# Another order of evictions, exponentials and normalisations in the attention of the first chunks, and two weight loads without their wait

## The chip, the cores and the metric

The kernel runs on the 8 cores of one Trainium2 chip. Each core computes one sequence of the batch with the same program and its own data; nothing is exchanged between cores. The time is the device time of the slowest core in microseconds (us). Five engines of a core work beside each other, each through its own list of instructions in order: TensorE (PE), VectorE (DVE), ScalarE (ACT), GpSimd (POOL, which here only issues loads and stores) and SyncE (SP, which here only issues loads, stores and transposes by DMA). They meet at semaphores.

## What is computed

One layer: normalisation, linear attention with a rotary embedding and a causal state, projection, residual; then normalisation, a projection with the signs of a weight matrix, residual. Cut to what matters:

```python
def _phi(x): return jax.nn.elu(x) + 1.0

q, k, v = heads(x @ Wq.T), heads(x @ Wk.T), heads(x @ Wv.T)   # 16 heads of 64
q, k = _rope(q, k); q, k = _phi(q), _phi(k)
def step(carry, qkv):                     # over the 4096 positions
    K_sum, KV = K_sum + k_t, KV + k_t[..., :, None] * v_t[..., None, :]
    num = einsum('bhd,bhde->bhe', q_t, KV)
    den = maximum(einsum('bhd,bhd->bh', q_t, K_sum), EPS)
    return (K_sum, KV), num / den[..., None]
attn = Y @ Wo.T

x = x + attn(_layernorm(x))               # x: (8, 4096, 1024) f32
x = x + einsum('bsi,oi->bso', _layernorm(x), sign(weight))
```

## The kernel before

The 4096 positions of a core are cut into 32 chunks of 128. A chunk c goes through: normalisation 1 (moments on DVE, `ln_rstd` and `ln_first` on ACT), a transpose of the normalised chunk (lnAT), the projections q, k and v on PE, their evictions from PSUM on ACT (`evict_q`, `evict_k` into qk, `evict_v` into vaug), rope on DVE (`rope_products`, `rope_parts`), the exponential on ACT (`exponent`) and the sum of its parts on DVE (`feature`, which writes phi), transposes of phi into qT and kT, the scores on PE (`scores`), their eviction on ACT (`evict_A` into Asb) and the causal mask on DVE (`causal`), the sums from the state and from the chunk on PE (`from_state`, `from_chunk`), the division on DVE (`divide`), a transpose of the result (YT), the wo projection and the first residual; then normalisation 2 (`ln_second`), its transpose (lnBT), the wf projection with the signs of wf (`sign` on ACT) and the second residual. Between chunks `update` adds to the state in PSUM and `state`, `state_last` copy it out on ACT.

All of it is staged over several chunks, and the order of the work on every engine is written out by hand: lines 365 to 480 (PE), 761 to 816 (DVE), 966 to 1033 (ACT) and 1190 to 1202 (SP) hold the start-up with chunks 0 to 5, the loops `for i in ITER` hold iterations 6 to 31, and each engine has a tail behind. Chunks 0 to 3 are projected first, in slices of two eighths of a weight matrix as the weights come in (`first_slice`, with all chunks of a slice behind one wait for its load), q and k of these chunks go through exponentials of half the size (part 0 for q, part 1 for k), and their normalised chunks and the q and k of chunks 0 and 1 are transposed on PE (`transpose`, evicted by `t_evict` and `t_evict_all`), the others by DMA transposes that SP issues. PSUM has 8 banks; a projection may only start when the two banks that it writes were evicted, which is what most waits on PE are for.

POOL issues the weights in the order wq, wk, wv, wo, with some chunks of x between, in slices of 256 rows; the queue then holds x of chunk 6. The wf slices (lines 1112 to 1120) wait there for landed transposes of kT: slices 0 and 1 for that of chunk 2, slice 2 and x of chunk 7 for that of chunk 3, slice 3 and x of chunk 8 for that of chunk 4.

The waits of PE that the prediction speaks of are lines 395 (qT), 401 to 410 (kT and vaug), 412 to 418 (vaug, lnAT), 424 to 428 (Asb, qk, the mask), 430 to 432 (Asb), 436 to 440 (kT, qk), 447 (lnAT), 454 to 460 (the state, kT, qk), 472 to 480, and 518 (Asb) in the loop.

Of the kernel before, what the change touches and what calls it, by code (L numbers as in the profile page):

```python
# [66 lines left out]
def has(c):  # L67
    return 0 <= c < N


def build_program():
# [14 lines left out]
    with ExitStack() as es:  # L86
# [78 lines left out]
        def slotq(c):  # L165

            return 16 * (c // 2)
# [46 lines left out]
        def _(pe):  # L214
# [31 lines left out]
            def first_slice(w, name, a, chunks, done):  # L246

                pe.wait_ge(s_w[name][a], 16)
                for c in chunks:
                    for half in range(2):  # L250

                        if name == "wq" and a == 0:
                            pe.wait_ge(a_T, c + 1)
                            pe.wait_ge(v_T, c + 1)
                        elif name == "wk" and a == 0:
                            pe.wait_ge(a_q, qk_done(c, half))
                        elif name == "wv" and a == 0:
                            pe.wait_ge(a_k, qk_done(c, half))
                        for k in (2 * a, 2 * a + 1):
                            m = pe.matmul(bank(2 * c + half), ln1T[c][:, k, :],  # L260
                                          w[:, k * D + half * 512:k * D + half * 512 + 512],
                                          start=(k == 0), stop=(k == 7), skip_group_check=True)
                        if a == WS - 1:
                            m.then_inc(done, 1)
# [127 lines left out]
            first_slice(wk, "wk", 3, (0, 1), p_k)  # L392
            q_transpose(1)
            first_slice(wk, "wk", 3, (2,), p_k)
            pe.wait_ge(a_T, T_Q[1] + 1)
            proj_half(6, ln1T[3], wk, 0, p_k)
            first_slice(wv, "wv", 0, (0, 1, 2), p_v)
            proj_half(7, ln1T[3], wk, 1, p_k)
            for a in (1, 2):
                first_slice(wv, "wv", a, (0, 1, 2), p_v)  # L400
# [158 lines left out]
        def _(ve):  # L559
# [136 lines left out]
            def rope(c):  # L696
                rope_products(c)
                rope_parts(c)
# [29 lines left out]
            def t_evict(n, dst):  # L728

                ve.wait_ge(p_T, 2 * n + 2)  # L730
                src = bank(5) if n == 1 else kvb
                ve.tensor_copy(out=dst[:, 4:8, :],
                               in_=src.rearrange("p (k t) -> p k t", t=128)).then_inc(v_T, 1)
# [57 lines left out]
            rope_parts(2, 1)  # L791
            ln_bias(4, -1)
            rope_products(3, 1)
            feature(2, 1)
            rope_parts(3, 1)
            ln_moments(5, -1)
            t_evict(8, ln1T[0])
            ln_bias(5, -1)
            causal(0)
            feature(3, 1)  # L800
            divide(0)
            causal(1)
            rope(4)
            ln_moments(6, -1)
            divide(1)
            ln_bias(6, -1)
            causal(2)
            feature(4)
            rope_products(5)
            divide(2)  # L810
            rope_parts(5)
            residual1(0)
# [37 lines left out]
        def _(ac):  # L850
# [144 lines left out]
            evict_k(3, 6)  # L995
            ln_rstd(4, -1)
            t_evict_all(6, kT[0])
            exponent(2, 1)
            ln_first(4)
            evict_v(2, 4)  # L1000
            t_evict_all(7, kT[1])
            evict_v(0, 0)
            evict_v(1, 2)
            t_evict(8, ln1T[0])
            evict_v(3, 4)
            exponent(3, 1)
            ln_rstd(5, -1)
            evict_A(0)
            ln_first(5)
            evict_q(4, 4)  # L1010
            evict_A(1)
            state(1)
            evict_k(4, 0)
            state_last(1)
            evict_v(4, 4)
            evict_A(2)
            ln_rstd(6, -1)
            exponent(4)
            state(2)
            evict_q(5, 0)  # L1020
            state_last(2)
            evict_k(5, 2)
            ln_first(6)
            evict_A(3)
            state(3)
            state_last(3)
            sign(0)
            exponent(5)
            evict_v(5, 4)
            evict_A(4)  # L1030
            state(4)
            sign(1)
            state_last(4)

            for i in ITER:
                evict_q(i, 0 if i == I0 else 4)
                ln_rstd(i + 1, i - 6)
                if i == I0:
                    evict_k(i, 2)
                if has(i + 1):  # L1040
                    ln_first(i + 1)
                if i > I0:
                    evict_k(i, 0)
                evict_v(i, 4)
                if i == N - 1:
                    ln_second(i - 6)
                evict_A(i - 1)
                exponent(i)
                state(i - 1)
                if i < N - 1:  # L1050
                    ln_second(i - 6)
                if i == I0:
                    sign(2)
                state_last(i - 1)
                if i == I0:
                    sign(3)
# [13 lines left out]
        def _(gp):  # L1070
# [37 lines left out]
            for a in range(WS):  # L1108
                load_w(wo, wo_d, "wo", a)
            load_x(6)  # L1110

            gp.wait_ge(d_kT[0], slotq(2))
            for a in range(2):
                load_w(wf, wf_d, "wf", a)
            gp.wait_ge(d_kT[1], slotq(3))
            load_w(wf, wf_d, "wf", 2)
            load_x(7)
# [17 lines left out]
        def _(sy):  # L1135
# [55 lines left out]
            sy.wait_ge(v_phi, unit(0, 1) + 1)  # L1191
            load_tables(TE, TF, "1")
            transpose_k(2)
            transpose_ln1(5)
            transpose_qk(3)
            transpose_y(0)
            transpose_y(1)
            transpose_qk(4)
# [72 lines left out]
```

## Time and profile before

| | |
|---|---|
| median of 3 runs | 652.62 us (651.41 to 653.95) |
| the profiled execution | 651.87 us |
| its span on the slowest core (7) | 650.4 us |
| spans of the 8 cores | 645.8 to 650.4 us |
| busy on core 7: PE, DVE, ACT, POOL | 628.3, 471.4, 362.7, 58.2 us |
| DMA moved | 97.99 MB, mean 151 GB/s |

The rows of the trace are read as follows. In a timeline a row begins with the start and the duration in us and ends with the number of instructions put together; in brackets stands the idle time of the engine just before it and what ended it. The end of a matmul is modelled. Chunks are not named in the rows: they follow from the order. In the windows the pair behind a stretch is its length and PE's busy time, followed by the granted share of TensorE's clock, the busy share of the DMA engines and GB/s. For DMAs the last number is the time from issue to landing in us.

### The profile page before, as it was taken

What the parts mean: (1) busy time and instruction counts of PE and PEld (TensorE: products, weight loads), DVE (VectorE), ACT (ScalarE), POOL (GpSimd) and SP (SyncE); (2) the same over time, 40 slices, a digit from 0 to 9 for tenths busy, and PEclk for the clock granted to TensorE, in tenths of its full rate; (3) what the DMA queues carried; (4) which work ended last, traced back from release to release, by engine and by line L of the source; (5) the groups of instructions that cost most, each with busy time, mean ns of one, the idle gap of its engine ahead of it and who ended that gap; (6) DMA issues with size and microseconds to landing.
All of it is one profiled execution on the core that took longest, in us unless ns stands there. A gap on an engine that the chain in (4) does not pass through costs nothing.

```text
span 650.4 us, 14090 instructions; the slowest of 8 cores (645.8 to 650.4 us)
## 1 busy us (share of the span) xinstructions
PE 628.3 (97%) x4641; PEld 306.8 (47%) x4641; DVE 471.4 (72%) x812; ACT 362.7 (56%) x606; POOL 58.2 (9%) x106
## 2 busy tenths in 40 slices
PE   5899898999999999999999999999999999999998
PEld 2344453444444444444454444444444444444443
DVE  3479588676777787777778777778877777876675
ACT  3456777766645556655555565455566445555321
POOL 8000000000000000000000000000000000000000
PEclk9899999899999999999999999999999999999999
DMA  8999799548676676667567667676765766554555
GB/s 181 182 187 188 123 153 168 121 92 194 156 159 147 145 152 150 159 164 149 135 150 167 148 158 167 135 149 139 165 160 147 162 149 146 114 126 119 131 113 179
DMA packets 178935, 97.99 MB, mean 151 GB/s; under 512 B 161840, under 2 KB 162224, under 8 KB 178864
## 3 DMA queue, kind: packets, MB, share of 16 engines
q1 hardware_dynamic: 161616, 43.60, 38.8%
q0 software_dynamic: 17248, 53.48, 31.1%
q8 instruction: 39, 0.64, 0.4%
q14 instruction: 32, 0.26, 0.1%
HBM read 51.18 MB, written 16.78 MB: 104 GB/s over the span
## 4 chain that ended last, share of the span: by engine, by line
PE 90%; DMA 5%; DVE 2%; issue 1%; ACT 1%; SPq 1%; POOL 0%; DVEq 0%; ACTq 0%; POOLq 0%
PE R L217 76%; PE R L260 5%; DMA kT<-phi 3%; PE R L285 2%; DMA xr<-x 2%; PE R L337 2%; PE R L314 2%; PE R L326 1%; PE R L329 1%; SPq L1142 1%; PE R L230 0%; DVE bn L609 0%; DVE phi L715 0%; ACT vaug L926 0%; POOL wq L1072 0%
## 5 line engine op out<-in xcount | busy, mean ns | idle before, releaser
L217 PE MATMUL R<-wo,YT 128*128 128x512 bf16 x512 | 115.5, 379 | 0.7 <-ACT Asb L958 0.6
L217 PE MATMUL R<-wv,lnAT 128*128 128x512 bf16 x464 | 106.1, 382 | 3.7 <-DMA kT<-phi 2.7
L217 PE MATMUL R<-wq,lnAT 128*128 128x512 bf16 x464 | 105.0, 379 | 0.5 <-ACT vaug L926 0.5
L217 PE MATMUL R<-wk,lnAT 128*128 128x512 bf16 x464 | 105.0, 379 | 0.4 <-ACT qT L894 0.4
L217 PE MATMUL R<-wf,lnBT 128*128 128x512 bf16 x448 | 101.3, 379 | 0.0
L909 ACT CAST qk<-R 128x512 bf16<-128x512 f32 x64 | 36.6, 588 | 115.8 <-PE R L217 115.6
L670 DVE TENSOR_TENSOR rot<-qk,tabS_s 128x2048 bf16<-128x2048 bf16 (+1 forms) x36 | 39.8, 1105 | 67.9 <-ACT qk L917 67.0
L217 PEld LDWEIGHTS R<-wo,YT 128*128 128x128 bf16 x512 | 48.2, 98 | 54.7 <-issue 0.9
L217 PEld LDWEIGHTS R<-wv,lnAT 128*128 128x128 bf16 x464 | 45.5, 98 | 59.3 <-issue 5.4
L934 ACT ACTIVATE qk<-qk 128x2048 bf16<-128x2048 bf16 (+1 forms) x36 | 62.3, 1730 | 16.7 <-DVE qk L690 16.5
L217 PEld LDWEIGHTS R<-wk,lnAT 128*128 128x128 bf16 x464 | 45.3, 98 | 55.1 <-issue 0.8
L217 PEld LDWEIGHTS R<-wq,lnAT 128*128 128x128 bf16 x464 | 45.2, 98 | 54.7 <-issue 0.7
L958 ACT CAST Asb<-R 128x512 bf16<-128x512 f32 x128 | 65.7, 601 | 5.2 <-PE R L285 2.3
L217 PEld LDWEIGHTS R<-wf,lnBT 128*128 128x128 bf16 x448 | 43.8, 98 | 52.6
L926 ACT CAST vaug<-R 128x512 bf16<-128x512 f32 x64 | 37.1, 592 | 42.5 <-PE R L217 42.4
L1094 POOL DMA_DIRECT2D out<-xr x28 | 15.0, 537 | 389.4 <-DMA kT<-phi 338.0
L861 ACT ACTIVATE lnv<-mv,epsc 128x2 f32<-128x2 f32 x39 | 11.5, 296 | 55.9 <-DVE mv L619 36.0
L676 DVE TENSOR_TENSOR qk<-qk,tabC_s 128x2048 bf16<-128x2048 bf16 (+1 forms) x36 | 39.8, 1107 | 3.8
L877 ACT ACTIVATE lnA<-xs,nmr,rstd 128x1024 bf16<-128x1024 f32 x28 | 34.8, 1242 | 13.2 <-DVE nmr L631 13.2
L688 DVE TENSOR_TENSOR rot<-rot,qk 128x2048 bf16<-128x2048 bf16 (+1 forms) x36 | 39.7, 1104 | 2.9
L715 DVE TENSOR_TENSOR phi<-rot,qk 128x2048 bf16<-128x2048 bf16 (+1 forms) x36 | 39.5, 1096 | 1.7 <-ACT qk L934 1.7
L724 DVE TENSOR_TENSOR Asb<-Asb,mask_s 128x2048 bf16<-128x2048 bf16 x32 | 38.7, 1208 | 1.7 <-ACT Asb L958 1.7
(78 smaller groups left out, 697.3 us busy)
## 6 DMA issues: line engine op xcount, KB each, us to landing
xs<-x POOLq DMA_DIRECT2D x28, 512.0 KB, 5.9
out<-xr POOLq DMA_DIRECT2D x28, 512.0 KB, 3.2
xr<-x POOLq DMA_DIRECT2D x26, 512.0 KB, 5.3
wq<-wqT POOLq DMA_DIRECT2D x4, 512.0 KB, 15.1
wk<-wkT POOLq DMA_DIRECT2D x4, 512.0 KB, 27.5
wv<-wvT POOLq DMA_DIRECT2D x4, 512.0 KB, 37.6
wo<-woT POOLq DMA_DIRECT2D x4, 512.0 KB, 51.2
wf<-wfT POOLq DMA_DIRECT2D x4, 512.0 KB, 8.3
```

The source lines that it names most:

```text
L217: m = pe.matmul(bank(b), lhs[:, k, :], w[:, k * D + half * 512:k * D + half * 512 + 512], start=(k == 0), stop=(k == 7))
L260: m = pe.matmul(bank(2 * c + half), ln1T[c][:, k, :], w[:, k * D + half * 512:k * D + half * 512 + 512], start=(k == 0), stop=(k == 7), sk ...
L670: ve.tensor_tensor(out=r.rearrange("p (h x j) -> p h x j", x=2, j=32), in0=swapped, in1=tabS[:, c * 64:(c + 1) * 64].rearrange("p (x j) -> ...
L676: ve.tensor_tensor(out=t.rearrange("p (g j) -> p g j", j=32), in0=t.rearrange("p (g j) -> p g j", j=32), in1=tabC[:, c * 32:(c + 1) * 32]. ...
L688: ve.tensor_tensor(out=r, in0=r, in1=t, op=ALU.add).then_inc(v_rope, 1)
L715: ve.tensor_tensor(out=phi[c % 3][:, own], in0=rot[:, turned], in1=qk[c % 3][:, own], op=ALU.add).then_inc(v_phi, 1)
L724: ve.tensor_tensor(out=av, in0=av, in1=maskt[:].unsqueeze(1).broadcast_to([128, H, 128]), op=ALU.mult).then_inc(v_mask, 1)
L877: ac.activation(ln1[c % 2][:], x_first(c)[:], AF.Identity, bias=nmr[:, 0:1], scale=rstd[:, 0:1]).then_inc(a_ln1, 1)
L909: ac.copy(qk[c % 3][:, half * 512:half * 512 + 512], bank(b + half)).then_inc(a_q, 1)
L926: ac.copy(vv[:, half * 8:half * 8 + 8, 0:64], bank(b + half).rearrange("p (h e) -> p h e", e=64)).then_inc(a_v, 1)
L934: ac.activation(qk[c % 3][:, own], qk[c % 3][:, own], AF.Exp).then_inc(a_ex, 1)
L958: ac.copy(Asb[c % 2][:, b * 512:(b + 1) * 512], bank(b)).then_inc(a_A, 1)
```

## The change

Five places are edited. On PE one slice of wv for chunk 0 is put ahead of the wait for qT of chunk 1. On DVE the features of k of chunks 2 and 3, the division of chunk 0, the feature of chunk 4 and the moments of chunk 6 change places with their neighbours. On ACT the evictions of v of chunks 2 and 3 and of q of chunk 4 go ahead of exponentials and normalisations, and the rstd of chunk 6 and a `sign` go back; in the last iteration the scores are evicted ahead of the normalisation of chunk 25. On POOL the first two wf slices lose their wait. On SP the transposes of q and k of chunk 3 are parted and that of the normalised chunk 5 put between.

```diff
             first_slice(wk, "wk", 3, (2,), p_k)
+            first_slice(wv, "wv", 0, (0,), p_v)
             pe.wait_ge(a_T, T_Q[1] + 1)
             proj_half(6, ln1T[3], wk, 0, p_k)
-            first_slice(wv, "wv", 0, (0, 1, 2), p_v)
+            first_slice(wv, "wv", 0, (1, 2), p_v)
...
             rope_products(3, 1)
-            feature(2, 1)
             rope_parts(3, 1)
             ln_moments(5, -1)
             t_evict(8, ln1T[0])
+            feature(2, 1)
             ln_bias(5, -1)
             causal(0)
+            divide(0)
             feature(3, 1)
-            divide(0)
             causal(1)
             rope(4)
+            divide(1)
+            feature(4)
             ln_moments(6, -1)
-            divide(1)
+            causal(2)
+            rope_products(5)
             ln_bias(6, -1)
-            causal(2)
-            feature(4)
-            rope_products(5)
             divide(2)
...
             t_evict_all(6, kT[0])
-            exponent(2, 1)
+            evict_v(2, 4)
             ln_first(4)
-            evict_v(2, 4)
             t_evict_all(7, kT[1])
             evict_v(0, 0)
             evict_v(1, 2)
+            evict_v(3, 4)
             t_evict(8, ln1T[0])
-            evict_v(3, 4)
-            exponent(3, 1)
+            exponent(2, 1)
             ln_rstd(5, -1)
             evict_A(0)
+            evict_q(4, 4)
             ln_first(5)
-            evict_q(4, 4)
             evict_A(1)
+            exponent(3, 1)
             state(1)
...
             evict_A(2)
-            ln_rstd(6, -1)
             exponent(4)
             state(2)
             evict_q(5, 0)
             state_last(2)
             evict_k(5, 2)
-            ln_first(6)
+            ln_rstd(6, -1)
             evict_A(3)
             state(3)
+            ln_first(6)
             state_last(3)
-            sign(0)
             exponent(5)
             evict_v(5, 4)
             evict_A(4)
             state(4)
+            sign(0)
             sign(1)
...
                 evict_v(i, 4)
+                evict_A(i - 1)
                 if i == N - 1:
                     ln_second(i - 6)
-                evict_A(i - 1)
                 exponent(i)
...
             load_x(6)
-
-            gp.wait_ge(d_kT[0], slotq(2))
             for a in range(2):
                 load_w(wf, wf_d, "wf", a)
+
             gp.wait_ge(d_kT[1], slotq(3))
...
             transpose_k(2)
+            transpose_q(3)
             transpose_ln1(5)
-            transpose_qk(3)
+            transpose_k(3)
             transpose_y(0)
```

## Rows read from the trace of the kernel before

**Rows 1.** The chain that ended last, by engine, from the page.

```profile
PE 90%; DMA 5%; DVE 2%; issue 1%; ACT 1%; SPq 1%; POOL 0%; DVEq 0%; ACTq 0%; POOLq 0%
```

**Rows 2.** Windows, PE: five of core 7, then one of core 4.

```profile
58.00:75.00 17.00, 14.29 (x134) 1.00 0.94 145
...
92.00:116.00 24.00, 20.48 (x179) 0.98 1.01 175
116.00:136.00 20.00, 19.81 (x197) 0.94 0.52 119
...
155.00:590.00 435.00, 435.00 (x3211) 1.00 0.66 150
...
116.00:118.00 2.00, 2.00 (x26) 0.50 0.83 238
...
92.00:116.00 24.00, 22.72 (x229) 1.00 1.06 177
```

**Rows 3.** Timeline of PE, core 7: the instructions with idle time before them.

```profile
46.39 1.89 PE L217 MATMUL R<-wk,lnAT 128*128 128x512 bf16 x8 [0.39 <-ACT qT L894]
...
62.42 3.61 PE L217 MATMUL R<-wv,lnAT 128*128 128x512 bf16 x16 [0.99 <-ACT vaug L926]
...
67.57 3.61 PE L217 MATMUL R<-wq,lnAT 128*128 128x512 bf16 x16 [0.54 <-ACT vaug L926]
...
73.69 0.65 PE L337 MATMUL R<-vaug,Asb 128*128 128x65 bf16 x16 [1.18 <-ACT qk L909]
...
91.09 0.45 PE L314 MATMUL R<-vaug,phi 128*64 128x65 bf16 x16 [1.05 <-DVE phi L715]
...
114.33 2.96 PE L217 MATMUL R<-wv,lnAT 128*128 128x512 bf16 x8 [2.69 <-DMA kT<-phi]
```

**Rows 4.** Cores: span and mean granted clock.

```profile
core 0: 649.5 us, clock 0.995
...
core 4: 648.8 us, clock 0.995
...
core 7: 650.4 us, clock 0.995
```

**Rows 5.** Timeline of ACT, core 7.

```profile
58.72 0.99 ACT L894 CAST kT<-R 128x1024 bf16<-128x1024 f32 x1
...
61.70 1.06 ACT L926 CAST vaug<-R 128x512 bf16<-128x512 f32 x2
...
67.78 1.08 ACT L934 ACTIVATE qk<-qk 128x1024 bf16<-128x1024 bf16 x1
...
69.30 2.03 ACT L958 CAST Asb<-R 128x512 bf16<-128x512 f32 x4
...
90.33 1.07 ACT L917 CAST qk<-R 128x512 bf16<-128x512 f32 x2
```

**Rows 6.** Timeline of DVE, core 7.

```profile
99.06 1.28 DVE L750 TENSOR_TENSOR xr<-R,xr 128x512 f32<-128x512 f32 x2
```

**Rows 7.** DMA issues, core 7, from 15.3, 43, 74.6 and 75.5; last, all of kT.

```profile
xs<-x POOLq DMA_DIRECT2D x1, 512.0 KB, 56.2
...
qT<-phi SPq DMA_TRANSPOSE x1, 18.8
...
wf<-wfT POOLq DMA_DIRECT2D x2, 512.0 KB, 10.1
...
wf<-wfT POOLq DMA_DIRECT2D x1, 512.0 KB, 11.2
kT<-phi SPq DMA_TRANSPOSE x1, 13.2
...
kT<-phi SPq DMA_TRANSPOSE x30, 3.1
```

**Rows 8.** Timeline of ACT, then of PE, core 7, in the last iteration.

```profile
593.79 1.24 ACT L888 ACTIVATE lnB<-xr,nmr,rstd 128x1024 bf16<-128x1024 f32 x1
...
595.66 3.61 PE L217 MATMUL R<-wo,YT 128*128 128x512 bf16 x16 [0.56 <-ACT Asb L958]
```

## The prediction

> **What bounds the kernel now.** I read the chain that ended last first: PE carries 90% of it, DMA 5%, everything else a few per cent [rows 1]. So every microsecond that counts is one in which PE stands still or runs at its lower clock. The windows of core 7 then show where it does: from 155 to 590 us PE is busy for 435.00 of 435.00 us, while it lacks 2.71 us of the 17 between 58 and 75 and 3.52 us of the 24 between 92 and 116 [rows 2]. The main loop is full; a reordering of the start-up can only take back idle time there, and what it takes back moves the rest of the span forward unchanged.
>
> PE's timeline names the idle pieces [rows 3]: 0.39 us ahead of the k projection of chunk 3 (for qT), 0.99 us ahead of the v projection of chunk 3 (for vaug: v of chunk 2 still in its bank), 0.54 us ahead of the q projection of chunk 4 (vaug of chunk 3), 1.18 us ahead of the products of chunk 0 (qk of chunk 4, evicted after the normalisation of chunk 5), 1.05 us ahead of the state update of chunk 2. These five sum to 4.15 us. The sixth, 2.69 us at 114.33, waits for a transposed kT. It has a second price: the granted clock averages 0.98 over the 24 us around it and 0.94 over the 20 us behind [rows 2], a loss of 24 x 0.02 + 20 x 0.06 = 1.7 us; between 116 and 118 it reads 0.50, the 1.2 GHz level, and PE had just stood still.
>
> The metric is the slowest of 8 cores, so the table of cores comes next [rows 4]: core 7 ends at 650.4, core 0 at 649.5, core 4 at 648.8. Core 4 has 22.72 us of work in 92 to 116 where core 7 has 20.48 [rows 2]: it does not pay the kT waits, it is merely late from the first microseconds, and no edit touches that. It will set the end if core 7 is cured.
>
> **The profiled time.** That execution took 651.87 us for a span of 650.4, so 1.47 us lie around it; it is 0.75 us below the median of 652.62. I sum against the profile and put the difference on the median.
>
> **Part 1, one wv slice ahead of the wait for qT.** Four matmuls fill the 0.39 us. But the next wait on PE is for the eviction of kT of chunk 0, which ACT starts at 58.72 and ends at 59.71 [rows 5], and nothing ahead of it on ACT or VectorE is moved. PE will wait there for about 0.45 us instead. Worth 0 by itself.
>
> **Part 2, ScalarE and VectorE up to chunk 2.** I walk ACT with the durations of [rows 5, 8]: 1.06 us for a pair of evictions, 0.99 for a transposed tile, 1.24 for a normalisation, 1.08 for a half exponential, 2.03 for the four evictions of scores, less 0.1 where one starts inside the tail of the other. From 59.7: v of chunk 2 until 60.7 (was 62.7), normalisation 4 until 61.8, kT until 62.7, v of chunks 0, 1 and 3 until 65.6, lnAT until 66.1, the half exponential until 67.1, rstd of chunk 5 until 67.7, scores 0 until 69.6 (was 71.3), q of chunk 4 until 70.6, normalisation 5 until 71.8, scores 1 until 73.6, the last half exponential until 74.6. The half exponential at 67.1 and the feature behind it let the transpose of kT of chunk 2 go at about 68. PE's blocks of 16 projection matmuls take 3.45 us from start to start (3.61 with the tail of the last [rows 3]). On PE the 0.99 us go wholly. The wait at 67.57 stays a wait (for lnAT now), about 0.5 us, but at 66.2. The 1.18 us go, since q and the mask are both ready by 71.1; behind them a new one of about 0.5 us appears, as the k projection of chunk 4 needs the first bank of scores 1 at 72.2. Two blocks from there bring PE to the update of chunk 1 at 79.2, two more to that of chunk 2 at 88.4, and so on through the times named in part 4. The half exponential that was moved back delays phi of chunk 3 to 75.4, and with it the transpose of kT of chunk 3, which SP's queue let out no sooner than that before [rows 7].
>
> **Part 3, chunks 2 to 4.** The state copy of chunk 2 no longer stands behind the rstd of chunk 6, so the 1.05 us ahead of its update go; but scores 3 then wait about 0.3 us for k of chunk 5 (1.07 us for the pair [rows 5]). VectorE's chain behind that k (two products, a division, three parts, the residual of chunk 0, which began at 99.06 and ended 1.28 later [rows 6]) stays as long as it was and moves forward with it, so core 4's 1.28 us of idle in 92 to 116 stay about as they are. Sum of the new waits: 0.45 + 0.5 + 0.5 + 0.3 = 1.75 us. VectorE's own moves (division 0 ahead of the feature of chunk 3, moments of chunk 6 behind the feature of chunk 4) lie inside this walk: no consumer of them is later than the waits just named.
>
> **Part 4, two wf slices without the wait.** They now stand directly behind the x of chunk 6, which lands 56.2 us after its issue at 15.2, at 71.4 [rows 7]. The pair took 10.1 us in the median, the second 11.2 and so the first 9.0: 2.2 us apart, and 0.7 us for the later issue make 2.9. In a running queue I take 3 us each (estimate from that), so both are in at about 77.4. What shares the DMA engines with them is paid in the transposes: one qT took 18.8 us while weights streamed, kT of chunk 3 took 13.2 us against the pair of wf [rows 7]. Lower bound for kT of chunk 2, issued at about 68: 3.1 us, the median of all; upper bound 18.8. I take that it lands just behind the stream, at about 78, as kT of chunk 3 did, whose 13.2 us are only 2.0 more than those of the slice issued beside it. PE asks for it at 79.2, so it is hidden with about 1 us to spare; lnAT of chunk 5, two behind, is wanted at 81.4. In return kT of chunk 3 escapes its 13.2 us and lands near 80, so wf slice 2 with x 7 starts near 80 instead of 75.4 + 13.2 = 88.6, and slice 3 with x 8, released by the next kT, near 92. Then kT of chunk 4 is wanted at 97.6 and there by about 92, kT of chunk 5 wanted at 109 and there by about 106: the 2.69 us and the 1.7 us of clock go on core 7. The bill: lnAT of chunk 6, issued near 93, falls into slice 3. Bounds 0 to 2 us on PE; I take 0.3, nearer the low end as PE wants it only at about 100.5 and the stream ends about then.
>
> **Part 5, the last iteration.** ACT normalises for 1.24 us at 593.79, and PE idles 0.56 us at 595.66 for the scores behind it [rows 8]. With the scores first this goes. The normalised chunk is then 1.9 us later; its FFN comes three blocks of 16 matmuls after that point on PE, which hide it.
>
> The transposes of ln1, q and k on SP are issued in another order (qT of chunk 3 ahead of ln1 of chunk 5); the queue there is not full, and both waits are for things done by 72. I cost it at nothing; without that cover it would be one issue, 1.2 us, ahead of kT of chunk 3.
>
> **Sum.** A core without kT waits: 4.15 - 1.75 - 0.3 + 0.56 = 2.7 us. Core 4: 648.8 - 2.7 = 646.1. Core 7: 650.4 - 2.7 - 2.2 (its extra idle, 22.72 less 20.48) - 1.7 = 643.8. Core 0 had part of the kT waits and lands near 645.5. The slowest is core 4: 650.4 becomes 646.1, 4.3 us less. On the median: 652.6 - 4.3 = **648.3 us**, 0.66% faster.
>
> **Rival A, slower: kT of chunk 2 is held by wf.** It is the transpose that the two slices now meet. At the 18.8 us of [rows 7] it lands at 68 + 18.8 = 86.8; PE stands from 79.2, 7.6 us, then loses 1.7 us at the low clock. On core 4: 646.1 + 9.3 = 655.4, or 652.6 + (655.4 - 650.4) = 657.6 at the median. For it: that row. Against it: the stream ends after two slices and the last of wo here, and core 4's PE asks later. It decides from a landing past about 82, where 2.6 us of waiting and 1.7 us of clock eat the 4.3 us of gain.
>
> The Trainium skill, DMA: Bandwidth & Descriptors, under Queues, rings and completion order, says that each DMA engine takes turns between its queues packet by packet, so the slices, standing in another queue, would slow kT of chunk 2 but not stop it. That is rival A's mechanism, and the trace agrees with the slowing: 18.8 us against 3.1.
>
> **Rival B, no change that can be told: new waits take the old ones' place.** If ACT's remaining order costs 1 us more than I walked, and lnAT of chunk 6 its full 2 us, the common gain falls from 2.7 to about 0 to 0.6 us, and only core 7's own excess goes: core 4 ends at 648.5, 652.6 - 1.9 = 650.7. For it: each eviction I move forward puts another one back, on an engine that was already full between 58 and 76.
>
> **Rival C, the loads do not do what they should.** Slices 2 and 3 are still released by kT landing and can still catch the next kT; then core 7 keeps its waits and the slow clock and gains 2.7 us alone: 652.6 - 2.7 = 649.9.
>
> **How the numbers follow.** Forecast 0.58 (about 646.5 to 649.5), rival B 0.22, rival C 0.12, rival A 0.08. About 0.5%, or 3.3 us, is what a measurement of this kernel can tell from no change: faster means below 649.3. From the forecast's 0.58 a few hundredths lie above that line, from B and C a few below it: faster 0.58, same 0.34, slower 0.08. The range runs from 645.0 (core 4 also rid of most of the new waits, 1.75 + 0.3, and a little of its late start by chance) to 652.3, which takes in B and C and leaves out A.
>
> **What would show it.** Right: on PE no idle time for vaug at 61 to 63 and none for kT after 97; kT of chunk 3 landing near 80 and wf slice 2 issued right then; the loop still full; the scores of the last iteration without 0.56 us. Wrong: PE idle ahead of the update of chunk 1 for kT (rival A), ahead of the q projection of chunk 6 for lnAT, or a granted clock of 0.5 anywhere after 60 us. The likeliest error is in which core is slowest: the late start varies by 2 us and more between cores, and the gain counts only on the latest of them.

## The result, and the profile after

| | before | after |
|---|---|---|
| median (21 executions each, same chip) | 652.62 us | 649.36 us |
| lowest | 650.83 us | 647.01 us |
| the profiled execution | 651.87 us | 647.27 us |
| its span, and that of all cores | 650.4, 645.8 to 650.4 us | 645.7, 643.1 to 645.7 us |

The medians differ by 3.3 us. The ratio is 0.9955, with a 95% interval of 0.9938 to 0.9972: 0.45% faster, which is more than its interval and just inside the 0.5% that the prediction named as its line between faster and the same. Executions in which the cores of a whole die ran slower are counted in the medians of the table and left out of the ratios and of the ranges below; 19 of the changed kernel remain, from 647.01 to 654.20 us, with a median of 648.40 us. The forecast was 648.3 us: the median of the table lies 1.1 us above it, and that of the 19 meets it. The profiled execution was forecast at 646.1 + 1.47 = 647.6 us and took 647.27. That it came so close is in part luck, as it is the fourth fastest of the 19.

The chain of the page, by engine, answers to [rows 1]: PE's share fell from 90% to 84%; it is the chain of another core, whose first 20 us run through POOL, a load and VectorE.

```profile
PE 84%; DVE 6%; DMA 4%; issue 3%; ACT 2%; DVEq 0%; POOL 0%; SPq 0%; ACTq 0%; POOLq 0%
```

The cores, span and mean granted clock, answer to [rows 4]. Core 0 ends last, not core 4; core 7 gave up 6.0 us, core 4 4.5 and core 0 3.8.

```profile
core 0: 645.7 us, clock 0.997
...
core 4: 644.3 us, clock 0.997
...
core 7: 644.4 us, clock 0.997
```

The windows of PE on core 7 answer to [rows 2]: in 58 to 75 PE is busy 15.32 us instead of 14.29, in 92 to 116 23.22 instead of 20.48, and the clock of 0.98 and 0.94 is 1.00 now. The loop is as full as it was. Only 116 to 136 got worse, 18.21 instead of 19.81.

```profile
58.00:75.00 17.00, 15.32 (x137) 1.00 1.09 186
92.00:116.00 24.00, 23.22 (x216) 1.00 0.63 132
116.00:136.00 20.00, 18.21 (x140) 1.00 0.69 106
155.00:590.00 435.00, 435.00 (x3266) 1.00 0.69 149
```

PE's timeline names what is left, here on core 0 (all its rows with an idle time of 0.4 us or more from 55 to 128; the numbers in brackets are the idle time and what ended it). It answers to [rows 3], of core 7. The waits for qT at 46, for vaug at 62 and 67, for qk at 73, for phi at 91 and for kT at 114 have no row any more. In their place stand waits for kT's eviction, lnAT, the first scores, qk and the residual, each about half a microsecond, and one of 1.35 us for a kT that the prediction does not name.

```profile
60.36 0.61 PE L230 MATMUL R<-ident_s,phi 128*128 128x128 bf16 x8 [0.56 <-ACT kT L895]
...
66.90 3.61 PE L217 MATMUL R<-wq,lnAT 128*128 128x512 bf16 x16 [0.62 <-ACT lnAT L902]
...
72.95 3.61 PE L217 MATMUL R<-wk,lnAT 128*128 128x512 bf16 x16 [0.50 <-ACT Asb L959]
...
89.63 0.62 PE L285 MATMUL R<-qT,kT 64*128 64x128 bf16 x16 [0.45 <-ACT qk L918]
...
98.81 0.45 PE L314 MATMUL R<-vaug,phi 128*64 128x65 bf16 x16 [0.68 <-DVE xr L751]
...
126.95 1.89 PE L217 MATMUL R<-wv,lnAT 128*128 128x512 bf16 x8 [1.35 <-DMA kT<-phi]
```

The loads answer to [rows 7] (core 0; the last number is the time from issue to landing). The first is kT of chunk 2, issued at 68.50; the second is kT of chunk 3, issued at 79.07, with 3.3 us where [rows 7] has 13.2.

```profile
kT<-phi SPq DMA_TRANSPOSE x1, 10.7
...
kT<-phi SPq DMA_TRANSPOSE x1, 3.3
```

Where the time of core 7 went can be read from the start of four blocks of projections in its timeline of PE: the q projection of chunk 6, the wo projections of chunks 1 and 2, and the last wf projection. A wait of PE for kT of chunk 4 is shown ahead of them. Before:

```profile
100.93 0.45 PE L314 MATMUL R<-vaug,phi 128*64 128x65 bf16 x16 [0.70 <-DMA kT<-phi]
...
102.84 3.62 PE L217 MATMUL R<-wq,lnAT 128*128 128x512 bf16 x16
...
119.41 3.62 PE L217 MATMUL R<-wo,YT 128*128 128x512 bf16 x16
...
135.40 3.62 PE L217 MATMUL R<-wo,YT 128*128 128x512 bf16 x16
...
633.17 13.98 PE L217 MATMUL R<-wf,lnAT 128*128 128x512 bf16 x64
```

After:

```profile
99.45 3.62 PE L217 MATMUL R<-wq,lnAT 128*128 128x512 bf16 x16
...
111.69 3.61 PE L217 MATMUL R<-wo,YT 128*128 128x512 bf16 x16
...
129.91 3.62 PE L217 MATMUL R<-wo,YT 128*128 128x512 bf16 x16
...
626.99 14.16 PE L217 MATMUL R<-wf,lnAT 128*128 128x512 bf16 x64
```

The first is 3.39 us earlier, of which 0.79 is a start that was earlier by chance (a transpose of phi on PE that the change does not move starts at 43.74 instead of 44.53; the first of these transposes starts anywhere between 40.8 and 44.3 us on the eight cores of the profile after); 2.60 us remain. Of these 0.35 come from the loads, as core 7 had waited 0.70 us for kT of chunk 4 at 100.93 and now waits 0.35 us in that place, for the residual; 2.25 come from the order. The second is 7.72 us earlier: 4.33 us more, the wait for kT of chunk 5 and its half clock. The third is only 5.49 us earlier: 2.23 us are given back between 112 and 130, 1.61 of them in a wait for kT of chunk 6 and 0.32 in one for the divided sums. The last is 6.18 us earlier: 0.69 us from the last iteration.

### The profile page after: what moved, and what is told of

It is laid out like the page before. It is cut to its first block, busy times and chain, and to the rows that moved or that the text cites. A ratio compares the mean times of both kernels' runs of the same rounds, so it can differ in the third digit from the quotient of the medians.

```text
span 645.7 us, 14090 instructions; the slowest of 8 cores (643.1 to 645.7 us)
## 1 busy us (share of the span) xinstructions
PE 627.5 (97%) x4641; PEld 306.6 (47%) x4641; DVE 471.5 (73%) x812; ACT 362.0 (56%) x606; POOL 58.2 (9%) x106
## 4 chain that ended last, share of the span: by engine, by line
PE 84%; DVE 6%; DMA 4%; issue 3%; ACT 2%; DVEq 0%; POOL 0%; SPq 0%; ACTq 0%; POOLq 0%
PE R L217 72%; PE R L260 3%; PE R L285 2%; DMA xr<-x 2%; PE R L337 2%; PE R L314 2%; PE R L326 1%; DVE bn L601 1%; DMA kT<-phi 1%; PE R L329 1%; DVE rot L671 1%; DMA lnAT<-lnA 1%; DVE rot L689 1%; DVE bn L610 1%; DVE Ysb L579 1%
## 5 line engine op out<-in xcount | busy, mean ns | idle before, releaser
L878 ACT ACTIVATE lnA<-xs,nmr,rstd 128x1024 bf16<-128x1024 f32 x28 | 34.8, 1243 | 13.2 <-DVE nmr L632 13.2
L579 DVE TENSOR_TENSOR Ysb<-R,rden 128x896 bf16<-128x896 f32 x32 | 34.9, 1091 | 6.1 <-DVE rden L575 5.9
```

What stands on the lines that cost most here:

```text
L579: ve.tensor_tensor(out=Ysb[c % 2][:, 0:896].rearrange("p (b j e) -> p b j e", b=2, e=64), in0=Ra[:, :, :, 0:64], in1=rden[:, 0:14].rearran ...
L878: ac.activation(ln1[c % 2][:], x_first(c)[:], AF.Identity, bias=nmr[:, 0:1], scale=rstd[:, 0:1]).then_inc(a_ln1, 1)
```

## The experiments

They ran on three chips, each beside runs of the kernel before on its own chip: 652.65 us on the first (652.62 beside the result), 654.05 on the second, 653.36 on the third. A ratio is always to these. The theory: the order and the loads each bring about half; the loads work by freeing kT of chunks 3 to 5, and they cost what they do to lnAT of chunk 6. The rivals were that one of the two does all of it, that the loads harm kT of chunk 2 (rival A), and that each new wait eats an old one (rival B).

**The loads alone.** The kernel before, with

```diff
-            gp.wait_ge(d_kT[0], slotq(2))
             for a in range(2):
                 load_w(wf, wf_d, "wf", a)
```

> The kernel before with only the two wf slices loaded without their wait. My theory: the loads cure the waits for kT of chunks 4 and 5 (0.70 and 2.69 us on core 7 before, with 1.7 us of slow clock) and leave the five common pieces of idle time (0.39, 0.99, 0.54, 1.18, 1.05 us) as they were, so the slowest core becomes one that had no kT waits: 652.6 - 1.3 = about 651.3 us, the third wf slice issued near 81 instead of 89. Rival (the loads do nothing, since slices 2 and 3 still catch the next kT): 652.6 us and waits for kT between 97 and 115 on some core. Rival (the loads hold kT of chunk 2): over 654 us, with PE idle ahead of the update of chunk 1.

Measured: 650.58 us, 0.9976 (0.9962 to 0.9989). No core waits for a kT, and the idle pieces of the old order stand on all eight, as on core 0:

```profile
64.77 3.61 PE L217 MATMUL R<-wv,lnAT 128*128 128x512 bf16 x16 [0.98 <-ACT vaug L926]
...
76.03 0.65 PE L337 MATMUL R<-vaug,Asb 128*128 128x65 bf16 x16 [1.16 <-ACT qk L909]
...
93.43 0.45 PE L314 MATMUL R<-vaug,phi 128*64 128x65 bf16 x16 [1.05 <-DVE phi L715]
```

The loads bring 0.24% by themselves, 1.6 us (the medians differ by 2.1), and only through kT. Rival C is out.

**The order alone.** The changed kernel with the wait put back:

```diff
+            gp.wait_ge(d_kT[0], slotq(2))
             for a in range(2):
                 load_w(wf, wf_d, "wf", a)
```

> The changed kernel with the wait ahead of the first two wf slices put back, so all edits but the loads. My theory: the new order takes 2.7 us from every core, and the waits for kT stay where slices and transposes meet: 652.6 - 2.7 = about 650.0 us in the median, with idle time for kT of chunks 3 to 5 on some cores (0.5 to 3 us). Rival (the order alone does it all, the loads are idle): 649.4 us as the changed kernel. Rival (the new waits take back what the old ones cost): 652 us.

Measured: 650.81 us, 0.9970 (0.9957 to 0.9983). In its profile the slowest core (1, 650.6 us, mean clock 0.991) pays on lnAT; that of chunk 5 took 11.6 us beside the two wf slices, which kT of chunk 2 had just released:

```profile
85.06 5.30 PE L217 MATMUL R<-wq,lnAT 128*128 128x512 bf16 x16 [2.39 <-DMA lnAT<-lnA]
...
108.12 3.61 PE L217 MATMUL R<-wq,lnAT 128*128 128x512 bf16 x16 [2.31 <-DMA lnAT<-lnA]
```

Behind the first wait 16 matmuls take 5.30 us instead of 3.61. Cores 3 and 4 wait 1.61 and 2.23 us for lnAT of chunk 5 too, which the expectation had not named; of the kT that it had named only that of chunk 5 was waited for, 1.97 us on core 6. The order brings 0.30% or 2.0 us, the loads 0.24% or 1.6 us, the two together 0.45% or 2.9 us. Each of these is known to about 0.9 us, so which is the larger, and whether the two fall short of their sum, is not shown; and the order alone had to pay for lnAT of chunk 5, which the change does not.

**One more slice in front.** The price of rival A, made by moving slice 2 up as well:

```diff
-            for a in range(2):
+            for a in range(3):
                 load_w(wf, wf_d, "wf", a)
             gp.wait_ge(d_kT[1], slotq(3))
-            load_w(wf, wf_d, "wf", 2)
             load_x(7)
```

> The changed kernel, with the third wf slice too loaded without a wait, right behind the first two. It measures the price of rival A, a kT of chunk 2 held by the stream. If a transpose that begins inside the stream lands only behind it, the stream ends 3 us later, near 81.5, kT of chunk 2 lands near 82 on every core, PE stands 2 to 3 us ahead of the update of chunk 1 and then loses 1 to 2 us at the low clock on some cores: 652 to 654 us. If the transposes get through by turns, kT lands as in the changed kernel, near 79, and the time stays at 649.4 us.

Measured: 652.59 us, 1.0004 (0.9990 to 1.0017): the whole gain is gone. Six cores wait 0.9 to 3.7 us for kT of chunk 2; core 4:

```profile
81.90 0.44 PE L314 MATMUL R<-vaug,phi 128*64 128x65 bf16 x16 [3.72 <-DMA kT<-phi]
...
84.75 4.05 PE L217 MATMUL R<-wq,lnAT 128*128 128x512 bf16 x15 [0.22 <-issue]
```

The slowest core (2, 651.0 us) lost its time elsewhere, at lnAT of chunk 6, and its clock with it:

```profile
105.21 6.14 PE L217 MATMUL R<-wq,lnAT 128*128 128x512 bf16 x15 [3.48 <-DMA lnAT<-lnA]
```

So rival A's mechanism is real and stands one slice away. What it costs by itself is not shown: on seven cores of this profile lnAT of chunk 6 was issued behind the last slice, and both waits are in the time. Two slices end at 78.5 us on core 0 of the changed kernel, kT of chunk 2 lands at 79.2, and PE wants it at 79.95.

**The changed kernel again,** with nothing edited, on the third chip:

> The changed kernel once more, as the measure for the three that follow. My theory: the ratio to the kernel before stays near 0.9955 where the granted clock of all cores is 0.99 and more. On the chip of e3 and e6 die 0 ran stretches of 5 to 13 us at a granted clock of 0.81 in the start-up, which no order of instructions takes back; on such a chip the ratio is nearer to 1 (0.997 to 1.0). Rival: the ratio is the same on both chips, and then e6's 1.0003 says that the wv slice is worth 0.4%.

Measured: 650.45 us, 0.9952 (0.9934 to 0.9970), the ratio of the first chip again. This profile caught what the first had not: core 5 ends at 649.4 us with a mean clock of 0.992, the seven others between 643.7 and 645.8. Its timeline of PE, in which 16 matmuls take 5.17 us behind the wait instead of 3.61:

```profile
104.91 5.17 PE L217 MATMUL R<-wq,lnAT 128*128 128x512 bf16 x16 [2.30 <-DMA lnAT<-lnA]
```

Its window of PE behind that (length, busy, granted clock, DMA share, GB/s):

```profile
104.00:110.00 6.00, 5.09 (x17) 0.72 0.88 170
```

The transfers issued there between 94 and 96, with their time to landing:

```profile
wf<-wfT POOLq DMA_DIRECT2D x1, 512.0 KB, 7.6
xs<-x POOLq DMA_DIRECT2D x1, 512.0 KB, 8.3
lnAT<-lnA SPq DMA_TRANSPOSE x1, 9.0
```

kT of chunk 4 landed at 94.11 and released wf slice 3 at 94.64 and x of chunk 8 behind it; lnAT of chunk 6, issued at 95.69, landed at 104.67, 1.0 us behind that x. It costs 2.30 us of idle time, and 6 x 0.28 = 1.7 us of clock. Core 5 had also started last: the first transpose of phi stands at 44.56 us on its PE, and at 41.07 to 43.41 on the others.

**Slice 3 behind lnAT of chunk 6.** The changed kernel with

```diff
             gp.wait_ge(d_kT[0], slotq(4))
+            gp.wait_ge(d_1T[0], slot1(6))
             load_w(wf, wf_d, "wf", 3)
```

> The changed kernel, with the last wf slice and x of chunk 8 also waiting for the landed transpose of the normalised chunk 6. It tells apart what makes one core of some executions end at 650 to 653 with a mean clock of 0.990 to 0.992 while the others end at 642 to 647. If it is that transpose, caught by the slice (1.49 us of idle on core 4 of the profile, 0.53 on core 1; over some 2.5 us the clock falls too), the idle time ahead of the q projection of chunk 6 is gone on all cores, the slow cores are gone and the median is about 647.5 us. If it is another transfer (kT of chunk 2 held by the first two slices, or kT of chunk 6), the median stays at 649.4 and cores at 0.990 to 0.992 stay; the slice now meets qT and kT of chunk 5, which could cost up to 1 us there.

Measured, on the first chip: 648.65 us, 0.9946 (0.9930 to 0.9963), between 647.68 and 649.25 in 6 executions where the changed kernel has 647.01 to 654.20. In its profile no core waits for lnAT of chunk 6, and none has a mean clock under 0.995. The late executions are gone, but the time as a whole can't be told from that of the changed kernel, as the two intervals overlap, and the 647.5 us of the theory did not come. Six cores still wait 1.2 to 1.7 us for kT of chunk 6, and core 2 0.68 us for that of chunk 5. That the clock falls over some 2.5 us of idle time, as the expectation has it, is not shown either; the last section tells what the waits of this study show of it.

**The feature of chunk 6 ahead of the mask,** on top of the last edit, so that kT of chunk 6 is issued about 1.1 us earlier (VectorE, first iteration of the loop only):

```diff
+                if i == I0:
+                    residual1(i - 5)
+                    feature(i)
+                    causal(i - 1)
+                else:
                     causal(i - 1)
                     residual1(i - 5)
                     feature(i)
```

> The changed kernel with the last wf slice behind the transpose of chunk 6 as in e4, and in iteration 6 the residual of chunk 1 and the feature of chunk 6 ahead of the mask of chunk 5. In the changed kernel five of eight cores idle 1.0 to 1.7 us at 125 us for kT of chunk 6, whose transpose took 4.4 to 5.0 us there against 3.1 on the other three; on those five a 16 KB packet of the instruction queue lies inside the transfer. With the feature 1.1 us earlier the transpose goes 1.1 us earlier: if the packet's time hangs on PE or on the clock of the start, it falls outside the transfer or the transfer ends in time, the wait falls to 0.5 us or less and the median is about 647.8 us (e4: 648.65). If the packet moves with the transpose (it is SP's or VectorE's own code), half a microsecond of the wait stays and the median is 648.3.

Measured, on the second chip: 652.15 us, 0.9966 (0.9950 to 0.9982). kT of chunk 6 takes 3.05 to 3.11 us on all 8 cores and no one waits for it. The slowest cores there are 0 to 2, which ran at 0.982 to 0.986 of the clock, so the time does not tell the 647.8 us of the theory from the 648.3 of the rival. And core 6 waited for kT of chunk 5, which the delayed slice had met:

```profile
112.07 3.13 PE L217 MATMUL R<-wv,lnAT 128*128 128x512 bf16 x8 [2.83 <-DMA kT<-phi]
```

A cure of one transpose moved the collision to the next.

**Slice 3 behind kT of chunk 5 instead,** with the feature ahead of the mask:

```diff
             gp.wait_ge(d_kT[0], slotq(4))
-            load_w(wf, wf_d, "wf", 3)
             load_x(8)
+            gp.wait_ge(d_kT[1], slotq(5))
+            load_w(wf, wf_d, "wf", 3)
```

> The changed kernel with the two late waits taken away: x of chunk 8 alone behind kT of chunk 4, the last wf slice behind kT of chunk 5, and in iteration 6 the feature of chunk 6 ahead of the mask. My theory: the slice then meets only the transpose of the normalised chunk 7, wanted some 7 us after its issue; no idle time for lnAT of chunk 6 (0.5 to 3.5 us in the changed kernel and its relatives), none for kT of chunk 6 (1.0 to 1.7 us), no clock of 0.5 behind a wait: 1.5 to 2.5 us below c1. Rival (the wait only moves on to the transpose of chunk 7): idle ahead of the q projection of chunk 7 of 1 us and more, and no gain over c1.

Measured, on the third chip, beside the changed kernel's 650.45: 648.03 us, 0.9916 (0.9899 to 0.9933), 647.22 to 648.67 in 6 executions. No core waits for kT or for lnAT of chunk 6, and no core drops to half clock past 30 us. One core of eight waits for lnAT of chunk 7:

```profile
118.75 3.63 PE L217 MATMUL R<-wq,lnAT 128*128 128x512 bf16 x16 [1.11 <-DMA lnAT<-lnA]
```

It is 0.8% faster than the kernel before, and its median is 2.4 us under that of the changed kernel on the same chip, with intervals that just do not overlap. Two things were edited at once, so what each of them brings is not shown. Some of the 2.4 us may be chance: two of the variants below, without the early wv slice and with the old order on SP, leave this place alone and took 649.21 and 648.57 us on this chip, with intervals that overlap with this one's.

**Without the early wv slice.** The changed kernel with part 1 undone:

```diff
-            first_slice(wv, "wv", 0, (0,), p_v)
             pe.wait_ge(a_T, T_Q[1] + 1)
             proj_half(6, ln1T[3], wk, 0, p_k)
-            first_slice(wv, "wv", 0, (1, 2), p_v)
+            first_slice(wv, "wv", 0, (0, 1, 2), p_v)
```

> The changed kernel without the wv slice ahead of the wait for qT. My theory: worth nothing by itself, because PE meets the wait for kT's eviction at the same moment either way: the 0.39 us come back at 46 us and the wait ahead of the second kT transpose falls from 0.56 to about 0.05 us; 649.4 us as the changed kernel. Rival (the slice is part of the gain): 649.8 us and all later rows on PE 0.4 us later.

Measured, on the second chip: 654.57 us, 1.0003 (0.9976 to 1.0029), which can't be compared with the first chip's result. In the start-up of core 0 PE ran at 0.81 of its clock there, in 34.5 to 46.8 us and twice more, which no profile from the other chips shows:

```profile
34.50:46.80 12.30, 12.30 (x54) 0.81 1.07 179
55.20:64.30 9.10, 9.10 (x42) 0.81 1.12 175
```

Its slowest core, 3, had such stretches too, and besides waited 2.11 us for lnAT of chunk 6. So it was run again beside the changed kernel on the third chip:

> The changed kernel without the wv slice ahead of the wait for qT, beside the changed kernel. My theory (part 1 is worth nothing): within 0.2% of c1. Rival (the slice carries the gain that e6 lacked): 0.4% above c1.

Measured: 649.21 us, 0.9930 (0.9909 to 0.9951), against 0.9952 for the changed kernel itself. The 0.39 us ahead of the k projection come back, here on core 0, and those ahead of the transposes of chunk 1 go:

```profile
47.26 1.89 PE L217 MATMUL R<-wk,lnAT 128*128 128x512 bf16 x8 [0.39 <-ACT qT L894]
```

Part 1 brings nothing that can be told, and the 0.4% of the rival are excluded.

**The last iteration alone.** The kernel before with

```diff
                 evict_v(i, 4)
+                evict_A(i - 1)
                 if i == N - 1:
                     ln_second(i - 6)
-                evict_A(i - 1)
```

> The kernel before with only the last iteration's edit (scores evicted ahead of the normalisation of chunk 25). My theory: the 0.56 us of idle ahead of the wo projection at 595.66 go and nothing behind takes them back: 652.6 - 0.6 = 652.0 us, about what the measurement can just see or not. Rival (the later normalisation delays its FFN): idle time ahead of a wf projection behind 600 us, and 652.6 or more.

Measured, on the second chip: 653.86 us, 1.0001 (0.9974 to 1.0027). The interval is wider than the 0.56 us in question, so the time settles nothing. The profile says more: the idle time of [rows 8] is gone on all cores. Four of them, the slowest (core 2) among them, wait for the lnAT of the last chunks in the tail; core 2:

```profile
637.54 10.52 PE L217 MATMUL R<-wf,lnAT 128*128 128x512 bf16 x47 [0.59 <-DMA lnAT<-lnA]
```

Such a wait, 0.2 to 1.6 us on one to six cores, stands in the tail of every profile of this study, of the kernel before and the changed one too. It is commoner with the edit: in the two profiles without it 2 of 16 cores wait 0.25 us or more there, in the twelve with it 45 of 96. So a price of the edit on some cores is likely, though what brings it was not traced; where a core has it, it takes about what the edit gives.

**The old order on VectorE.** The changed kernel with VectorE's start-up as it was before (all moves of the diff, of which the first is shown):

```diff
             rope_products(3, 1)
+            feature(2, 1)
             rope_parts(3, 1)
             ln_moments(5, -1)
             t_evict(8, ln1T[0])
-            feature(2, 1)
...
```

> The changed kernel with VectorE's old order in the start-up, ScalarE's new one kept. It tells whether the gain of the new order sits on ScalarE alone. My theory: no, the two go together: the feature of k of chunk 2 then waits at the head of VectorE's list for the half exponential, which ends at 67.1; behind it queue the parts of chunk 3, the moments of chunk 5 and half of the eviction of lnAT, so the q projection of chunk 4 starts near 72 instead of 66.2 and the time is about 655 us, slower than the kernel before. Rival (ScalarE's order carries it, VectorE has room): 649 to 650 us.

Measured, on the second chip: 665.81 us, 1.0157 (1.0129 to 1.0185), slower as expected but by much more. The timeline of VectorE on core 1, `feature(2, 1)`, then that of PE:

```profile
70.55 0.69 DVE L716 TENSOR_TENSOR phi<-rot,qk 128x1024 bf16<-128x1024 bf16 x1 [7.15 <-ACT qk L935]
```

```profile
75.33 6.57 PE L217 MATMUL R<-wq,lnAT 128*128 128x512 bf16 x16 [6.07 <-DVE lnAT L733]
```

The feature waits 7.15 us for an exponential that ScalarE now does behind seven other steps, and `t_evict(8)`, VectorE's half of lnAT, stands behind it; PE waits 6.07 us for that tile and runs the next 16 matmuls in 6.57 us instead of 3.61. What is moved back on ScalarE has to be moved back where VectorE waits for it.

**The old order on SP.** The changed kernel with

```diff
             transpose_k(2)
-            transpose_q(3)
             transpose_ln1(5)
-            transpose_k(3)
+            transpose_qk(3)
```

> The changed kernel with SP's old order (the normalised chunk 5 ahead of qT of chunk 3). My theory: the order of these two costs nothing either way: lnAT of chunk 5 is only ready at 72, and qT then goes behind it, so all three land at the end of the wf stream as before; within 0.2% of c1, with up to 1.2 us on kT of chunk 3, which has time. Rival: the queue is stuck behind the wait for chunk 5, qT and kT of chunk 3 come later, wf slices 2 and 3 later, and they catch kT of chunk 5 again: 1 to 3 us more than c1 on some core.

Measured, on the third chip: 648.57 us, 0.9935 (0.9911 to 0.9959), no slower than the changed kernel at 0.9952. The order of these transposes costs and brings nothing that can be told.

## Why the prediction was right, and where it was not

**What bounds it.** Right. All that the change gained was gained ahead of 130 us and in the last iteration; the loop is full in both.

**Part 1, worth 0.** Right, by the second pair of runs. The wait that took its place is the one named, for the eviction of kT of chunk 0: 0.45 us forecast, 0.56 measured.

**Parts 2 and 3, the order up to chunk 5.** Right in kind and nearly in size. Forecast were four new waits; on core 0 they read 0.56, 0.62, 0.50 and 0.45 us where 0.45, 0.5, 0.5 and 0.3 were named, 2.13 against 1.75. The residual ahead of the update of chunk 3 adds 0.68 there, of which the forecast said only that it would stay as it was. In the same chain 0.45 us ahead of the sums from the state of chunk 3 (for vaug) went, which was not forecast. By the q projection of chunk 6 4.15 - 1.75 = 2.4 us were due, and on core 7 2.25 came from the order; on cores 1, 3, 5 and 6, none of which waits for a kT up to there, 2.24 to 2.26 us came by the update of chunk 3. The five old waits were read on core 7: core 4, on which the forecast ends, had 1.10 us for the first scores and 0.45 for qk in place of the 1.05 for phi, and gained no less.

**Part 4, the loads.** Right in the main. The two slices end at 75.7 and 78.5 on core 0 (forecast about 77.4), kT of chunk 2 lands at 79.2, 10.7 us after its issue, with 0.8 us to spare (forecast 1 us). It lands 0.66 us after the stream does, which is the reading of the old kT of chunk 3 that the forecast took, and not the 18.8 us. kT of chunk 3 escapes and lands at 82.4 (forecast near 80). "The queue there is not full" was wrong of SP: the transpose of q of chunk 3 holds it for 5.41 us and that of lnAT behind it for 2.97, where 1.2 were counted, and kT of chunk 3 goes out at 79.07, 2.9 us after its phi. PE wants it at 88.7, which hides all of it; the run with the old order, no slower, agrees. Core 7 got back 0.35 + 4.33 = 4.7 us for kT and clock where 2.2 + 1.7 = 3.9 were counted. The Trainium skill, DMA: Bandwidth & Descriptors, under Queues, rings and completion order, has each DMA engine take turns between queues packet by packet. The trace agrees that a transpose that meets a stream is slowed and not stopped: between 70 and 78 us on core 0 the queue of the transposes moved 0.24 MB beside 0.81 MB of the loads. It still landed just behind the stream, 0.66 to 0.87 us after the second slice on all eight cores.

**Part 5.** Right for the idle time: 0.56 us forecast, 0.69 us on core 7. That nothing behind it takes it back does not hold on every core: a wait in the tail does on some (0.38 us on core 0).

**The step that failed: the bill of lnAT of chunk 6.** "Bounds 0 to 2 us on PE; I take 0.3." In the first profile it was 0 on core 0, 0.53 on core 1 and 1.49 on core 4:

```profile
101.91 3.40 PE L217 MATMUL R<-wq,lnAT 128*128 128x512 bf16 x15 [1.49 <-DMA lnAT<-lnA]
```

(The row shows 15 of the block's 16 matmuls. lnAT landed at 101.45, and PE starts 0.24 us after a landing in the complete rows, so this wait is nearer 1.3 us.) In the second profile it was 2.30 us and 1.7 us of clock on core 5, 4.0 us and twice the upper bound. The prediction had listed idle time for lnAT, and a clock of 0.5 past 60 us, among the signs of being wrong. Two things were missed. The wait was priced without what the clock does behind it, although the 2.69 us for kT in the same trace had just been priced with it. And it was priced for a typical core, while the time is that of the latest of eight: whether a core is caught hangs on whether its lnAT is issued before or after slice 3 (the last section has the count), and in 7 of the 19 executions of the changed kernel one core ended between 649.5 and 652.7 us, with a mean clock of 0.990 to 0.995, while the other twelve took 647.0 to 649.4 us in all. The seven lie 2.7 to 5.9 us above the forecast, and they lift the mean of the 19 from 648.0 to 649.6 us.

That those seven were all this wait is inferred from the one that a profile caught, and is not shown for each. For it speaks that none of the 12 executions with slice 3 moved, on the first and third chip, exceeds 649.25 us, while 14 of the 38 of the changed kernel and of the two variants that leave slice 3 alone exceed 649.4. But these 14 are spread unevenly, 6 of 9 for the changed kernel and 1 of 10 for the two variants on the same chip, and why is open.

**A wait that no one named.** kT of chunk 6 is late by 1.0 to 1.7 us on cores 0, 2, 5, 6 and 7. In the kernel before there is such a wait too, on cores 0 and 2 (1.27 us at 130.62 on core 0); the prediction read core 7 and did not see it. With the new order it is much commoner: 4 of 24 cores wait for this transpose in the three profiles of the old order, 40 of 64 in the eight of the new order that leave the feature of chunk 6 in its place, for 1.0 to 2.0 us. So it is a price of the change that the sum lacks. "What it takes back moves the rest of the span forward unchanged" does not hold here: the wait stands in the first iteration of the loop, and on core 7, where it was new, it took 1.61 us back.

**Which core is last.** Forecast core 4 at 646.1, core 0 at 645.5 and core 7 at 643.8; measured 644.3, 645.7 and 644.4. The prediction called this its likeliest error, and it cost nothing: the latest of the eight was 0.4 us off. Luck of the starts is in these numbers, as core 4 started 1.67 us earlier than in the profile before, core 0 1.00 and core 7 0.79. With the starts taken out (by the first transpose of phi on PE) cores 0 to 7 gained 2.7, 2.8, 3.6, 3.4, 2.8, 2.3, 3.2 and 5.2 us, where the forecast had 2.7 for a core without kT waits and 6.6 for core 7. A late core is not merely late, either. Here are the windows of PE of cores 4 and 7 of the kernel before; the granted clock averages 0.62 on cores 0 and 4, which start last, and 0.81 on the six others:

```profile
18.00:27.00 9.00, 6.79 (x24) 0.62 1.05 193
...
18.00:27.00 9.00, 6.94 (x31) 0.81 1.05 195
```

In the profile after it is core 3 that has 0.62 there, and it starts last; core 2 has 1.00 and starts first. What sets it was not tried.

**Rivals.** A did not come, and three slices instead of two make it. B came by half: its second condition, the full price of lnAT, holds on single cores of some executions; of its first, 1 us of dearer evictions, some 0.4 us came on core 0. C did not come.

## What to carry to other kernels

A load taken out from behind a wait ends earlier, but what it releases or meets moves with it: list every transfer that is issued while it runs, and give each its own deadline. Where the time is that of the latest of several cores, price a race between two transfers at what it costs the core that loses it, with the clock behind the wait, and not at its mean. And reorder an engine together with the engine that feeds it: without VectorE's half the same change came out 1.6%, some 10 us, slower than the kernel before.

## What the runs showed of the hardware

**A packet of the instruction queue can hold up a transpose.** kT of chunk 6 takes 3.1 us on some cores and 4.3 to 5.3 on others, with no load beside it. Here is what moved during it, on core 0 and on core 3 of the changed kernel (queue, kind: packets, MB, share of the 16 engines):

```profile
q1 hardware_dynamic: 2021, 0.50, 54.9%
q8 instruction: 1, 0.02, 1.3%
...
kT<-phi SPq DMA_TRANSPOSE x1, 4.7
```

```profile
q1 hardware_dynamic: 2004, 0.50, 83.6%
...
kT<-phi SPq DMA_TRANSPOSE x1, 3.1
```

In every profile of this study a slow kT of chunk 6 has one such packet begin and end inside it. Where one touches a fast kT, it begins 2.5 us or more after the issue and outlasts the transpose. The same holds of all transposes: in the 14 profiles, from 60 to 640 us and with no load beside them, none of the 9066 without such a packet between issue and landing took over 3.6 us, while 849 of the 2686 with one took over 4.0, up to 6.0. Issued 1.1 us earlier, kT of chunk 6 took 3.05 to 3.24 us on all 16 cores of the two runs that did so. What sets the moment of the packet was not tried.

**Issue order decides which of two transfers waits.** lnAT of chunk 6 took 3.3 us on core 0, where it was issued 2.4 us before slice 3, and 9.0 us on core 5 of the second profile, where it was issued 1.05 us after it; on core 4 of the first, 0.56 us after, 8.0 us. There is no exception in the 14 profiles: on 90 cores it was issued ahead of slice 3, took 3.1 to 5.3 us, and PE waited for it on none; on 22 it was issued behind, took 6.1 to 9.8 us, and PE waited 0.5 to 3.5 us on 12 of them.

**The clock behind a wait.** After the waits of 2.30, 2.39 and 3.48 us for lnAT above, the next 15 or 16 matmuls took 5.17 to 6.14 us instead of 3.61. Of PE's waits of 0.9 us and more between 50 and 600 us in the 14 profiles, none of the 147 of 1.97 us and less had a granted clock of 0.50, the 1.2 GHz level, in or behind it, and all fourteen of 2.39 us and more had. Of the six between 2.11 and 2.31 us three had, so the length of the wait alone does not decide it.
